# Attention and routed experts on one core: a rebuilt prelude in row and column quarters of TensorE, permuted heads, and first stacks partly filled from SBUF

### What is the reference?

```python
q = (x @ Wq + bq).reshape(B, S, H, Dh)            # B, S, H, Dh = 2, 1024, 16, 8
latent = x @ Wl + bl                              # 32 channels
k = (latent @ Wk + bk).reshape(B, S, H, Dh)
v = (latent @ Wv + bv).reshape(B, S, H, Dh)
scores = jnp.einsum('bihd,bjhd->bhij', q, k) * SCALE
attn = jax.nn.softmax(scores, axis=-1)
out = jnp.einsum('bhij,bjhd->bihd', attn, v).reshape(B, S, D) @ Wo + bo
x = layernorm(x + out)
...
x = layernorm(x + ffn(x))   # softmax router, top 2, capacity 80, gated experts
```

### What does the change do?

The projections are laid out anew: the four 512-token chunks of the latent are computed in four column quarters of TensorE into one PSUM bank, and keys and values are computed from them in four row quarters. Wk, Wv and bl are loaded four times over. The mean of the keys now comes from the summed latents, so the keys are centred by their bias when they leave PSUM. Columns of Wq and Wk are permuted on VectorE, so that the two heads that share a stack half lie interleaved in neighbouring partitions, and the DRAM scratch tensors have the pair as an inner dimension. Of the first stacks, set 0 takes its key rows straight from SBUF, and both sets take the shift rows straight from `bound`; the other first rows still go through DRAM, with the queries stored and loaded ahead of the keys. Loads of small inputs go to ScalarE's queue, the values' copy out of PSUM adds their bias and moves behind the flag, fewer fillers are issued around the flag and the first scores, and the loads of the experts' first weights are issued behind the stacks of the second turn. The diff is cut to its core.

```diff
--- before.py
+++ after.py
-LENGTH_BANK, GATE_BANK = 2, 0
-WARM = 8, 18, 8, 10, 14, 14, 26, 20, 3, 20, 14
+LENGTH_BANK, GATE_BANK = 2, 4
+WARM = 8, 8, 8, 10, 14, 14, 26, 20, 3, 2, 8, 4
...
-    c[:, C_HEAD:C_HEAD + QUAD] = np.arange(P)[:, None] // DH == np.arange(QUAD)
+    row, head = np.arange(P)[:, None], np.arange(QUAD)
+    c[:, C_HEAD:C_HEAD + QUAD] = (row // (2 * DH) == head // 2) & (row % 2 == head % 2)
...
-        kparts_d = dram("kparts_d", [B * H, 3 * DH, S], F32)
-        qparts_d = dram("qparts_d", [B * H, NSPLIT * DH, S], F32)
-        shift_d = dram("shift_d", [B * H, NSPLIT, S], F32)
+        kparts_d = dram("kparts_d", [B * H // 2, 3 * DH, 2, S], F32)
+        qparts_d = dram("qparts_d", [B * H // 2, NSPLIT * DH, 2, S], F32)
+        shift_d = dram("shift_d", [B * H // 2, NSPLIT, 2, S], F32)
...
+            sp.dma_start(wq_s[:, :], Wq).then_inc(s["wq_in"], 16)
+            sp.dma_start(xT_s[:, 0:S], xT[:, 0:S]).then_inc(s["xT0_in"], 16)
             sp.dma_start(wl_s[:, :], Wl).then_inc(s["latent_in"], 16)
-            sp.dma_start(xT_s[:, 0:S], xT[:, 0:S]).then_inc(s["latent_in"], 16)
-            sp.dma_start(wq_s[:, :], Wq).then_inc(s["wqkv_in"], 16)
-            sp.dma_start(xT_s[:, S:T], xT[:, S:T]).then_inc(s["xT_in"], 16)
-            sp.dma_start(wk_s[:, :], Wk).then_inc(s["wqkv_in"], 16)
-            sp.dma_start(wv_s[0:LAT, :], Wv).then_inc(s["wqkv_in"], 16)
-            sp.dma_start(wv_s[LAT:LAT + 1, :], bv.rearrange("(a n) -> a n", a=1)).then_inc(s["wqkv_in"], 16)
-            sp.dma_start(bl_s[:, :], bl.rearrange("(n a) -> n a", a=1)).then_inc(s["bias_in"], 16)
-            sp.dma_start(bq_s[:, :], bq.rearrange("(n a) -> n a", a=1)).then_inc(s["bias_in"], 16)
-            sp.dma_start(bk_s[:, :], bk.rearrange("(n a) -> n a", a=1)).then_inc(s["bias_in"], 16)
...
-            def store_parts(b):
-
-                for part_no in range(NSPLIT):
-                    part = [(high[t] if part_no == 0 else (q_f, k_f)[t][b])[:, :] for t in range(2)]
+            def store_queries(b):
+
+                for part_no, part in enumerate((high[0], q_f[b])):
                     sp.wait_ge(s["q_parts_ready"], NSPLIT * b + part_no + 1)
-                    sp.dma_start(qparts_d[b * H:(b + 1) * H, part_no * DH:(part_no + 1) * DH, :], part[0]
+                    sp.dma_start(qparts_d[b * 2 * HGS:(b + 1) * 2 * HGS, part_no * DH:(part_no + 1) * DH, :, :], part[:, :]
                                  ).then_inc(s["q_stored"], 16)
+
+            def store_keys(b):
+
+                for part_no, part in enumerate((high[1], k_f[b])):
                     sp.wait_ge(s["k_parts_ready"], NSPLIT * b + part_no + 1)
                     for slot in range(part_no, 3, NSPLIT):
-                        sp.dma_start(kparts_d[b * H:(b + 1) * H, slot * DH:(slot + 1) * DH, :], part[1]
+                        sp.dma_start(kparts_d[b * 2 * HGS:(b + 1) * 2 * HGS, slot * DH:(slot + 1) * DH, :, :], part[:, :]
                                      ).then_inc(s["k_stored"], 16)
 
-            def of_heads(rows_d, group, odd):
-
-                by_group = rows_d.rearrange("(g m a) r t -> g a r m t", m=HPG // 2, a=2)
-                return by_group[bass.ds(group, 1), odd].rearrange("g r m t -> (g r) m t")
+            def of_heads(rows_d, it, u, half):
+
+                return rows_d[bass.ds((it * 2 + u) * 2 + half, 1)].rearrange("g r m t -> (g r) m t")
+
+            def load_queries(it, u, done):
+
+                for half in range(2):
+                    for rep in range(NSPLIT):
+                        first = HALF_P * half + rep * NSPLIT * DH
+                        sp.dma_start(qst[u][first:first + NSPLIT * DH, :, :], of_heads(qparts_d, it, u, half)).then_inc(done, 16)
+
+            def load_keys(it, u, done):
+
+                for half in range(2):
+                    for rep in range(NSPLIT):
+                        first = HALF_P * half + rep * NSPLIT * DH
+                        sp.dma_start(kst[u][first:first + NSPLIT * DH, :, :],
+                                     of_heads(kparts_d, it, u, half)[rep * DH:(rep + NSPLIT) * DH]).then_inc(done, 16)
 
             def load_products(it, u, done):
-
-                for odd in range(2):
-                    kg, qg = of_heads(kparts_d, it * 2 + u, odd), of_heads(qparts_d, it * 2 + u, odd)
-                    for rep in range(NSPLIT):
-                        first = HALF_P * odd + rep * NSPLIT * DH
-                        rows = slice(first, first + NSPLIT * DH)
-                        sp.dma_start(kst[u][rows, :, :], kg[rep * DH:(rep + NSPLIT) * DH]).then_inc(done, 16)
-                        sp.dma_start(qst[u][rows, :, :], qg).then_inc(done, 16)
-
-            def load_shift(it, u):
-                for odd in range(2):
-                    first = HALF_P * odd + PROD
-                    sp.dma_start(qst[u][first:first + NSPLIT, :, :], of_heads(shift_d, it * 2 + u, odd)
-                                 ).then_inc(stacks_in[u], 16)
+                load_queries(it, u, done)
+                load_keys(it, u, done)
+
+            def load_shift(it, u, done):
+                for half in range(2):
+                    first = HALF_P * half + PROD
+                    sp.dma_start(qst[u][first:first + NSPLIT, :, :], of_heads(shift_d, it, u, half)).then_inc(done, 16)
 
...
-            store_parts(0)
-            sp.wait_ge(s["stack_set"], 4)
+            store_queries(0)
+            sp.wait_ge(s["k_parts_ready"], 1)
+            for half in range(2):
+                for slot in (0, 3):
+                    first = HALF_P * half + slot * DH
+                    sp.dma_start(kst[0][first:first + DH, :, :], high[1][2 * DH * half:2 * DH * (half + 1), :]
+                                 ).then_inc(stacks_in[0], 16)
             sp.wait_ge(s["q_stored"], 16 * 2)
+            load_queries(0, 0, stacks_in[0])
+            store_keys(0)
+            load_queries(0, 1, stacks_in[1])
             sp.wait_ge(s["k_stored"], 16 * 3)
-            load_products(0, 0, stacks_in[0])
+            load_keys(0, 1, stacks_in[1])
             sp.wait_ge(s["flag_ready"], 1)
             over = sp.alloc_register("over_sp")
             sp.reg_load(over, flag[0:1, 0:1])
-            sp.wait_ge(s["zero_stored"], 16)
-            sp.wait_ge(s["bound_stored"], 16 * B)
             with sp.If_ne(over, 0):
...
+            def next_stacks(it):
+                for u in range(2):
+
+                    sp.wait_ge(s["scores_ready"], (it - 1) * BODY_EXPS + (3 + u) * GROUPS)
+                    load_products(it, u, stacks_in[u])
+                    load_shift(it, u, stacks_in[u])
+
+            next_stacks(1)
             for g in range(RING):
                 load_weights(g)
-            with sp.Fori(1, B * HGS // 2) as it:
-                for u in range(2):
-
-                    sp.wait_ge(s["scores_ready"], (it - 1) * BODY_EXPS + (3 + u) * GROUPS)
-                    load_products(it, u, stacks_in[u])
-                    load_shift(it, u)
+            with sp.Fori(2, B * HGS // 2) as it:
+                next_stacks(it)
 
...
-            q_bank, k_bank = (0, 6), (2, 4)
-            pe.wait_ge(s["latent_in"], 32)
+            q_bank, k_bank, v_bank = (0, 1, 6, 7), (2, 3, 4, 5), (0, 1, 6, 7)
+
+            def queries(c):
+                pe.matmul(PS[:, q_bank[c], :], wq_p[:, :], xT_s[:, c * 512:(c + 1) * 512], start=True, stop=True
+                          ).then_inc(s["q_ps"], 1)
+
+            pe.wait_ge(s["w_permuted"], 1)
+            pe.wait_ge(s["xT0_in"], 16)
+            queries(0)
+            queries(1)
+
+            pe.wait_ge(s["latent_in"], 16)
+            pe.wait_ge(s["xT1_in"], 16)
+            for c in range(4):
+                mm = pe.matmul(PS[LAT * c:LAT * (c + 1), 2, :], wl_s[:, :], xT_s[:, c * 512:(c + 1) * 512],
+                               start=True, stop=True, skip_group_check=True)
+            mm.then_inc(s["lat_ps"], 1)
+            queries(2)
+            pe.wait_ge(s["w_permuted"], 2)
+            pe.wait_ge(s["lat_ready"], 1)
             for b in range(B):
-                if b:
-                    pe.wait_ge(s["xT_in"], 16)
+                rows = slice(2 * LAT * b, 2 * LAT * (b + 1))
+                mm = pe.matmul(PS[:, 4 + b, 0:1], wk_p[rows, :], latsum[rows, :], start=True, stop=True)
+            mm.then_inc(s["kmean_ps"], 1)
+            queries(3)
+            for c in range(4):
+                if c == 2:
+                    pe.wait_ge(s["kmean_ready"], 1)
+                rows = slice(LAT * c, LAT * (c + 1))
+                pe.matmul(PS[:, k_bank[c], :], wk_p[rows, :], lat_s[rows, :], start=True, stop=True).then_inc(s["k_ps"], 1)
+            pe.wait_ge(s["wv_in"], 16)
+            pe.wait_ge(s["q_sq_ready"], 2)
+            pe.wait_ge(s["q_f_ready"], 1)
+            for n in range(4):
+                for c in range(4):
+                    rows = slice(LAT * c, LAT * (c + 1))
```

(211 more changed lines are left out.)

119 lines of the change are left out of this document (57 added, 62 removed).

### Where does the old version spend its time?

How to read it: one execution, slowest core, us unless ns; L and a number is a source line. 1 busy time by engine, 2 the same in 40 slices (tenths; PEclk the granted TensorE clock), 3 DMA queues, 4 the chain that set the end, 5 groups by cost and what they waited for, 6 DMA issues and landing times.

```text
span 478.1 us, 7030 instructions
## 1 busy us (share of the span) xinstructions
PE 403.6 (84%) x2502; PEld 183.6 (38%) x2502; DVE 213.5 (45%) x437; ACT 296.5 (62%) x313; POOL 100.0 (21%) x101
## 2 busy tenths in 40 slices
PE   8983999999999999999999999988058899979500
PEld 2631322222222322223252232443024699879500
DVE  4750041244313442144438879588988112112163
ACT  3621799999999999999969989552000022213126
POOL 6000030000000000000000121021500767777602
PEclk9776999999999999999999999995579779989955
DMA  4289779956000660007601000000000148820063
GB/s 133 59 215 121 239 216 377 369 69 91 0 0 8 83 89 1 0 0 91 88 3 45 1 1 23 1 22 1 1 0 1 28 132 290 255 67 16 18 176 88
DMA packets 24005, 40.85 MB, mean 85 GB/s; under 512 B 4144, under 2 KB 16888, under 8 KB 23984
## 3 DMA queue, kind: packets, MB, share of 16 engines
q1 hardware_dynamic: 21872, 38.73, 32.8%
q0 software_dynamic: 2048, 1.72, 1.5%
q10 hardware_dynamic: 64, 0.13, 0.1%
HBM read 30.47 MB, written 11.01 MB: 87 GB/s over the span
## 4 chain that ended last, share of the span: by engine, by line
PE 61%; issue 11%; ACT 9%; DMA 7%; DVE 6%; SPq 2%; POOL 2%; ACTq 0%; POOLq 0%; DVEq 0%
PE PS L460 21%; PE PS L439 20%; ACT probs L713 7%; PE PS L622 5%; PE PS L644 2%; DMA xrow<-x_d,gidx 2%; PE PS L492 2%; DMA qst<-shift_d 2%; PE PS L627 2%; DMA kparts_d<-k_f 1%; PE PS L645 1%; PE PS L365 1%; PE PS L532 1%; POOL routed_d L1276 1%; PE PS L538 1%
## 5 line engine op out<-in xcount | busy, mean ns | idle before, releaser
L713 ACT ACTIVATE probs<-PS 128x1536 f32<-128x1536 f32 (+1 forms) x176 | 236.8, 1415 | 32.0 <-PE PS L439 29.9
L460 PE MATMUL PS<-probs,vst 128*32 128x512 f32 x1024 | 136.3, 605 | 0.2 <-ACT probs L713 0.2
L439 PE MATMUL PS<-qst,kst 34*128 34x512 f32 x512 | 122.4, 465 | 11.6 <-DMA qst<-shift_d 8.2
L439 PEld LDWEIGHTS PS<-qst,kst 34*128 34x128 f32 x512 | 50.2, 185 | 131.1 <-ACT probs L713 102.9
L911 DVE LOAD_MASK_SELECT den<-PS x16 | 0.2, 14 | 141.6 <-PE PS L460 141.6
L776 ACT ACTIVATE sil<-PS 128x320 f32<-128x320 f32 (+1 forms) x32 | 11.8, 370 | 75.3 <-PE PS L622 71.8
L913 DVE RECIPROCAL den<-den 128x512 f32<-128x512 f32 x16 | 53.6, 3353 | 0.6
L365 PE MATMUL PS<-zero 128*128 128x512 bf16 x155 | 44.0, 448 | 1.4 <-DVE zero L802 1.4
L1217 POOL COPY vst<-v_s 128x256 f32<-128x256 f32 x8 | 3.2, 399 | 176.6 <-PE PS L460 135.1
L1270 POOL DMA_INDIRECT xrow<-x_d,gidx x32 | 31.0, 970 | 38.5 <-issue 37.6
L460 PEld LDWEIGHTS PS<-probs,vst 128*32 128x32 f32 x1024 | 20.1, 108 | 47.4 <-issue 46.0
(11 more groups left out here) (197 smaller groups left out, 356.1 us busy)
## 6 DMA issues: line engine op xcount, KB each, us to landing
ring<-in_wgroups SPq DMA_DIRECT2D x16, 960.0 KB, 7.4
kst<-kparts_d SPq DMA_DIRECT2D x32, 128.0 KB
qst<-qparts_d SPq DMA_DIRECT2D x32, 128.0 KB
kparts_d<-k_high SPq DMA_DIRECT2D x4, 512.0 KB, 8.6
routed_d<-zero SPq DMA_DIRECT2D x8, 256.0 KB, 3.6
rt<-routed_d SPq DMA_DIRECT2D x8, 256.0 KB, 4.5
xT_s<-in_xT SPq DMA_DIRECT2D x2, 512.0 KB, 4.9
qparts_d<-q_high SPq DMA_DIRECT2D x2, 512.0 KB, 8.2
```

Source lines behind the costliest of these rows:

```text
L439: mm = pe.matmul(PS[:, 3 * (g % 2) + k % GU, :], kst[u][rows, pair, c * P:(c + 1) * P].bitcast(F32R), qst[u][rows, pair, ih * QH:(ih + 1) ...
L460: mm = pe.matmul(PS[32 * hd:32 * hd + 32, 6 + u, :], vst[u][:, c, hd, :], probs[:, of % ERING, k % GU, :], start=(c == 0), stop=(c == BT - 1),
L713: act.activation(probs[:, g % ERING, 0:n, :], PS[:, 3 * (g % 2):3 * (g % 2) + n, :], ACT.Exp, scale=SCALE).then_inc(s["exp_done"], 1)
```

### How long did it take before?

| | |
|---|---|
| three runs | 479.04, 479.86, 481.97 us |
| profiled execution | 479.92 us, span 478.1 us |
| TensorE busy | 403.6 us, 84% of the span |
| ScalarE busy | 296.5 us, 62% |
| VectorE busy | 213.5 us, 45% |
| mean granted TensorE clock | 0.909 of full speed |
| DMA | 40.85 MB, mean 85 GB/s |

### What did the forecast say?

The prediction took the chain of DMA waits ahead of the first scores as the bound: 479.9 - 16 (earlier scores) - 3 (fewer fillers) + 1 (keys of set 1) = 461.9, taken as 461.5 us, range 456 to 467.

### Faster or slower?

The kernel now needs 3.5% less time.

The changed kernel takes 466.16 us in the median of six executions (461.83 to 595.85), against 479.85 us before. The ratio of the undisturbed executions is 0.9645, with a 95% interval of 0.961 to 0.968: 3.6% faster, some 17 us. In two of the six (588.11 and 595.85 us) the mean granted clock of TensorE was 0.67 and 0.66 of full speed, against 0.92 to 0.93 in the other four; the ratio goes by the three shortest (461.83, 463.13 and 463.42 us) and leaves out these two and one of 468.9 us. The profiled execution (span 594.0 us) is one of the two, so the times in its trace are read here only up to the first scores and the fillers behind them.

What follows compares the result with a forecast made beforehand.

Steps and rivals of the forecast that it cites:

- an earlier start of the scores: Ahead of the first scores: they start near 28 us instead of 44.22, 16 us earlier, and everything behind is left alone.
- queries leave PSUM near 8 us and not 9.90: In the prelude: the queries no longer wait for the small inputs, so their evacuation starts near 8 us instead of 9.90.
- a store of 512 KB takes 8.2 us: Prelude, low query part: ready near 12.5 us, its store takes 8.2 us to land, both parts in DRAM near 21.5.
- the shift rows are in by about 24: First stacks, ahead of the first scores: the shift rows are in place by about 24 us.
- the queries' round trip ends last: Ahead of the first scores: the queries' way through DRAM is the last wait, set 0's loads landing near 28 us.
- The reduction of the lengths: In the prelude: it moves from 24.42 us to near 18.
- fewer fillers, 3 us: Behind the first scores: eight fillers at 0.26 us take 2 us where 14 took 4.97, which gives 3 us.
- The charge for the keys of set 1: Second set, needed near 43 us: its keys go through DRAM behind the queries and land at 40 to 45; 1 us charged.
- The way to a slower kernel that was named: Set 1's keys over 10 us late, TensorE loses its clock, second turn's stacks queue; near 485 us, slower kernel given 0.02.
- Loads of the experts' first weights: Ring loads, issued later: needed only some 200 us on, so they cost nothing.

### Why was the prediction right?

The prediction was 461.5 us with a range of 456 to 467; the three executions of the changed kernel that enter the ratio have their median at 463.1 us, and the five of when it was run again at 463.7 us. The reason given for it, an earlier start of the scores with all behind it unchanged, is what the runs show. Inside the sum several steps missed, and one of them came out near its forecast by luck.

**The main cause.** The first scores no longer wait for keys and shift rows to be stored to DRAM and read back. In the kernel before they start at 44.22 us, in the changed one at 29.48. With keys and shift rows sent through DRAM again, and the rest of the change kept, the kernel took 482.4 us, against 463.8 us with the copies from SBUF: 18.6 us, as much as the whole gain. With only the shift rows sent through DRAM the ratio to the kernel before was 0.9837 (0.9755 to 0.9919), between 1.0011 with nothing copied and 0.9635 with both: some 8 us for the keys' copies and some 10 for the shift rows', too close to say which is larger.

**The step "queries leave PSUM near 8 us and not 9.90" failed.** They left at 9.94. The prediction took the release by x for the last wait; behind it stood another, the bias `bq_s`, a DMA of 4-byte elements that landed at 9.9 us. The low query part was ready at 14.0 and not at 12.5.

**The step "a store of 512 KB takes 8.2 us" held by luck.** The store took 7.9 us, and both parts lay in DRAM at 21.9 us, where 21.5 was forecast (12.5 + 8.2 by itself gives 20.7). But the 8.2 us was a median of two stores that took 3.8 us, alone in the prelude, and 12.6 us, among the loads of the first scores, and the prelude's was the one to go by. In the changed kernel the stores run on half the DMA engines (below), and the second, which starts before the first has landed, takes 7.9 us. An estimate from these numbers: at 3.8 us, or a little more with the two stores overlapping, the low part would have been in DRAM near 18 or 19 us, some 3 to 4 us earlier. Whether the scores would then start earlier was not tried, since the shift rows landed only at 29.4.

**The step "the shift rows are in by about 24" failed, and "the queries' round trip ends last" held only by half.** The shift rows landed at 29.35 us. The reduction of the lengths was near its forecast (18.85 against 18), but ScalarE spent 4.7 us on issuing four copies of keys before it could take the square root, and the last copy of shift rows then took 5.0 us. The loads of the queries, issued from 21.9 us on, ended near 29 too, and so the scores started at 29.5 and not at 28: 14.7 us earlier than before and not 16. In another execution of the same kernel the queries came last. When GpSimd issued the four copies, the square root came 1.4 us behind the start of the reduction and not 3.7, and the time was the same (462.8 us, ratio 0.9618 with an interval of 0.9578 to 0.9657, against 0.9635 with 0.9604 to 0.9666). It seems that two paths end together, and that shortening one gives little.

**The term "fewer fillers, 3 us" was mis-sized.** The eight fillers behind the first scores took 3.53 us, 0.44 each, at the low clock, where 14 had taken 4.97 us: 1.4 us saved. Eight cost 2 us only on a warm engine, and by the first scores it was not warm: the granted clock was 0.50 there, after TensorE had stood idle for 4 us. With the old number of fillers, ahead of the first scores too, the clock was 1.0 and 14 of them took 3.19 us. That kernel took 466.0 us in the median of the executions that enter its ratio, 2.3 us more than the changed one. The intervals just overlap, and its trace doesn't have the loss at the first scores, so what the fillers cost elsewhere stays open.

**The charge for the keys of set 1 held in part.** They still go through DRAM and were forecast to land at 40 to 45 us, with 1 us of waiting. In four traces they landed at 45.9 to 47.3 us. TensorE waited 1.1 us for them in one execution of the changed kernel, and not at all in the other traced one, in which it was on the low clock and came to them later. Small gains ahead of these keys may be lost in the wait for them; that was not tried by itself.

**The way to a slower kernel that was named showed itself, in another size.** The prediction gave a slower kernel 0.02, and named as the strongest way to one that TensorE waits over 10 us for the keys of set 1, loses its clock and ends near 485 us. In no trace were the keys that late, yet in three of twelve executions of the changed kernel (583.9, 588.1 and 595.9 us) the mean granted clock was 0.66 to 0.69, and they took 120 to 130 us more than the others. None of the thirty executions of the kernel before did so (476.7 to 483.9 us). The ratio of 0.9645 says nothing of these, and who takes over the change has to count them.

**What the prediction did not see: the stores run at half their rate.** The new projections themselves do what they should. The first row is of the kernel before, the second of the changed one, both at full clock (start us, us, engine, line, what):

```profile
13.54 3.69 PE L384 MATMUL PS<-lat_s,wk_s 32*128 32x512 f32 x8
...
13.23 1.14 PE L424 MATMUL PS<-lat_s,wk_p 32*128 32x512 f32 x8
```

Four matmuls for the keys take 1.14 us against 3.69, and the reduction of the lengths starts 5.6 us earlier. The Trainium skill, TensorE: Matmul & The Clock Gate, section "Why this matters for your kernels", gives 3.07 times for four small row tiles run side by side; the trace's 3.69 to 1.14 is 3.2 times and agrees. Yet with the new projections and all stacks through DRAM in the old order the kernel took 479.5 us, a ratio of 1.0003 (0.9966 to 1.0039) to the one before. In the permuted layout a store of 512 KB goes to eight pairs of heads, before it went to 16 heads; in 4 us in which keys are stored the DMA share is 0.50 to 0.54 and the rate 178 to 205 GB/s, against 0.95 to 0.98 and 320 to 373 GB/s before, and the last store took 13.4 us against 6.85. The Trainium skill, DMA: Bandwidth & Descriptors, section "Rules for kernel authors", says that the size of the slowest dimension of an access limits how many of the 16 engines a DMA is spread over, so that one below 16 leaves engines idle. By that rule a slowest dimension of eight pairs leaves half of them idle; the trace's share of 0.50 agrees, and so do the stores' semaphores, which count 16 increments with the data before and eight in the new layout. A kernel before with only its stores cut to eight heads was not run. The copies from SBUF took the stores of set 0's keys off the path, but the queries' stores are still on it, and the keys of set 1 behind them; what stores over all the engines would give there is open.

**Loads of the experts' first weights.** Issuing them behind the second turn's stacks was forecast to cost nothing. From the third exponential to the end it is 426.6 us in the kernel before and 424.8 us in the changed kernel with its low keys issued by GpSimd, so no cost is seen; the later issue was not tried by itself.

**The sum.** With what the terms measured it is 479.9 - 14.7 - 1.4 + 1.1 = 464.9 us, against 463.1 measured. So part of the near hit of 461.5 comes from behind the third exponential, where 1.8 us less were spent in one pair of executions. Five kernels that differ ahead of that point needed 424.3 to 427.6 us from there on, so these 1.8 us are within the spread, and no cause is shown for them.

### What carries over to other kernels?

Ask of each tile on the start path whether it must go through DRAM at all: copying what is in SBUF already was worth as much as the whole gain here, while arithmetic that ended 4.3 us earlier was worth nothing as long as the round trip stayed and its stores ran on half the DMA engines. When a layout is permuted, look at the DMA share of its stores before and after: the last key store took 13.4 us here where it took 6.85. Before taking a median time for a transfer, look at the single ones in it, as 3.8 and 12.6 us made an 8.2 here. And before taking an input's arrival as the start of a stage, list every wait of its first evacuation, tiny biases of 4-byte elements included.

### What did the hardware show that was not expected?

TensorE's clock can stay at its lower level through dense work, and the same kernel does so in some executions and not in others. Three executions with the copies from SBUF were traced that did. In one of them, of the changed kernel with the old number of fillers, the stretches are these (us, busy of PE, PEld, DVE, ACT and POOL, PEclk, DMA share, GB/s):

```profile
40.00:44.00 4.00, 4.00 (x26) 1.20 (x25) 0.00 (x0) 3.79 (x4) 0.00 (x0) 1.00 0.56 113
44.00:48.00 4.00, 2.68 (x14) 0.84 (x13) 0.88 (x2) 2.62 (x3) 0.00 (x0) 0.84 0.29 35
48.00:52.00 4.00, 4.00 (x20) 0.90 (x19) 2.87 (x3) 2.33 (x2) 0.00 (x0) 0.50 0.37 70
...
90.00:140.00 50.00, 50.00 (x192) 12.96 (x184) 10.39 (x9) 29.64 (x23) 0.80 (x2) 0.50 0.48 105
```

At 46 us TensorE waited 1.3 us for the keys of set 1; the granted clock fell from 1.00 (2.4 GHz) to 0.50 (1.2 GHz) and stayed there, though TensorE was busy for all of the 50 us from 90 to 140. An execution of the changed kernel did the same behind a wait of 1.1 us. In the third, also of the changed kernel, no such wait came first: the clock was at 0.50 at the first scores, after 4 us of idling, and was still there at 300 us. The kernel with the low keys issued by GpSimd was at 0.50 at its first scores too, rose to 1.00 by 38 us, had no wait for the keys of set 1, and kept 1.00 until 300 us. The same stretch in these last two:

```profile
90.00:140.00 50.00, 50.00 (x192) 12.66 (x189) 9.63 (x10) 29.76 (x22) 0.80 (x2) 0.50 0.32 48
...
90.00:140.00 50.00, 49.34 (x318) 14.29 (x314) 15.96 (x14) 48.52 (x38) 0.40 (x1) 1.00 0.55 179
```

So a wait of about 1 us stood ahead of the fall in two of three traces. That it is the cause isn't shown: the executions of the same kernels that took 461.8 to 468.9 us were not traced, and may have had the wait as well. The Trainium skill, TensorE: Matmul & The Clock Gate, section "HAM oscillation — how this bites in real kernels", describes waits for DMA of some 3 to 5 us after which the engine starts again on the slow clock; the waits here were shorter, and that dense work did not bring the clock back is these traces' own finding. Why it did not come back was not tried.
